# A gated feed-forward kernel: the first body over all eight PSUM banks, three pairs of banks in the second, and the transposes behind h

### What is the reference?

```python
scale = cond @ norm_w.T + 1.0
ms = jnp.mean(x * x, axis=-1, keepdims=True)
h = x * (scale[:, None, :] * jax.lax.rsqrt(ms + EPS))
u = h @ up_w.T
val, gate = jnp.split(u, 2, axis=-1)
h = val * jax.nn.gelu(gate, approximate=False)
hq = act_quant(h)      # round(h * 127 / max|h| of the row), clipped, and divided again
wq = weight_quant(w)   # round(w / mean|w|) clipped to -1..1, and multiplied again
y = hq @ wq.T
return y + x
```

### What was edited?

In the first body TensorE now makes the blocks of one kind for all four tiles before the next kind: eight of the sixteen blocks fill the eight banks without a gelu or an h, and the other eight follow tile by tile as banks come free. In the second body three pairs of banks rotate by a fixed table, and from the third on two, as before. The loads are reordered: the columns of the second row of the first body and all its rows come before the later weight blocks, and one load of inputs goes out on ScalarE's queue. The first `rs` is made by VectorE for all four tiles at once, where GpSimd made it in two chains. ScalarE's and VectorE's work in the first two bodies is written out in a new order. From the third body on, the transpose of the tile before stands behind the second h and the row factors, where it stood ahead of the second h. The first body's third and fourth h lie in parts of the buffers of inputs not yet loaded. The warm-up matmuls are shorter.

```diff
@@ -32,7 +32,7 @@
...
-WARM_UP = 4, 1
+WARM_LONG, WARM_SHORT, WARM_BETWEEN = 4, 5, 3
...
@@ -124,7 +124,12 @@
...
-        first_ps = [[gate_ps[0], val_ps[0], gate_ps[1], val_ps[1]], [setup_ps, spare_ps, y_ps[0], y_ps[1]]]
+        pairs = [(gate_ps[0], val_ps[0]), (gate_ps[1], val_ps[1]), (setup_ps, spare_ps), (y_ps[0], y_ps[1])]
+        SECOND_PAIRS = [(0, 1), (2, 0), (1, 2), (0, 1)]
+        SECOND_FREED = [(5, 6), (7, 9), (10, 11), (12, 13)]
...
@@ -197,10 +202,36 @@
...
+        def freed(i, j, c):
+            if static(i) == 0:
+                return j + 1
+            if static(i) == 1:
+                return SECOND_FREED[j][c]
+            return HALVES * (i * TILES + j - 1) + c + 1
+        def pair(i, j, c):
+            if static(i) == 0:
+                return pairs[j]
+            if static(i) == 1:
+                return pairs[SECOND_PAIRS[j][c]]
+            return pairs[c]
...
@@ -261,23 +294,23 @@
...
-            for k in range(K):
-                sp.dma_start(xt_sb[:, 0, k, 0:TOK], x_cols[0, :, k, 0:TOK]).then_inc(xt_first_loaded[k], 16)
+            sp.dma_start(xt_sb[:, 0, 1, 0:TOK], x_cols[0, :, 1, 0:TOK]).then_inc(xt_first_loaded[1], 16)
             sp.dma_start(up_sb[:, 0, 1, :], up_t[:, 0, 1, :]).then_inc(up_first_loaded[1], 16)
-            sp.dma_start(x_sb[:, 0, :, :], x_rows[0]).then_inc(x_first_loaded, 16)
+            sp.dma_start(xt_sb[:, 0, :, TOK:body_tokens], x_cols[0, :, :, TOK:body_tokens]).then_inc(xt_loaded, 16)
             sp.dma_start(up_sb[:, 1, :, :], up_t[:, 1, :, :]).then_inc(up_loaded[0], 16)
+            sp.dma_start(x_sb[:, 0:ROWS, :, :], x_rows[0:ROWS].rearrange("b p j d -> p b j d")).then_inc(x_loaded, 16)
             sp.dma_start(up_sb[:, 2, :, :], up_t[:, 2, :, :]).then_inc(up_loaded[1], 16)
-            sp.dma_start(x_sb[:, 1, :, :], x_rows[1]).then_inc(x_loaded, 16)
             sp.dma_start(up_sb[:, 3, :, :], up_t[:, 3, :, :]).then_inc(up_loaded[2], 16)
-            sp.dma_start(xt_sb[:, 0, :, TOK:body_tokens], x_cols[0, :, :, TOK:body_tokens]).then_inc(xt_loaded, 16)
+            load_rows(1)
             sp.dma_start(down_sb[:, :, :], down_t).then_inc(down_loaded, 16)
-            load_body(1)
+            load_columns(1)
...
@@ -332,16 +360,11 @@
...
-            pool_wait(sumsq_ready, TILES // 2)
-            rsqrt(0, early, True)
-            pool_wait(sumsq_ready, TILES)
-            rsqrt(1, late, True)
+            pool.wait_ge(rs_ready, 2)
...
@@ -357,36 +380,54 @@
...
+            def first_body():
...
+                def sums_of(tiles, n):
                     for k in range(K):
-                        if n == 0:
-                            pe.wait_ge(xs_hi_ready, k + 1)
-                        if n == 1:
-                            pe.wait_ge(scale_ready, K)
                         pe.wait_ge(up_hi_ready, n * K + k + 1)
                         sums(tiles, n, k, xs_hi, up_hi, k == 0, False)
-                        if n == 0:
-                            pe.wait_ge(xs_first_ready, k + 1)
                         sums(tiles, n, k, xs_lo, up_hi, False, False)
                         pe.wait_ge(up_lo_ready, n * K + k + 1)
                         sums(tiles, n, k, xs_hi, up_lo, False, k == K - 1)
+                for k in range(K):
+                    pe.wait_ge(xs_hi_ready, k + 1)
+                    pe.wait_ge(up_hi_ready, k + 1)
+                    sums((0, 1), 0, k, xs_hi, up_hi, k == 0, False)
+                    pe.wait_ge(xs_first_ready, k + 1)
+                    sums((0, 1), 0, k, xs_lo, up_hi, False, False)
+                    pe.wait_ge(up_lo_ready, k + 1)
+                    sums((0, 1), 0, k, xs_hi, up_lo, False, k == K - 1)
+                pe.wait_ge(xs_ready, 1)
+                sums_of((2,), 0)
+                sums_of((3,), 0)
+                pe.wait_ge(scale_ready, K)
+                for j in range(TILES):
+                    sums_of((j,), 1)
+                for j in range(TILES):
+                    pe.wait_ge(gelu_ready, freed(0, j, 1))
+                    sums_of((j,), 2)
+                    pe.wait_ge(h_ready, freed(0, j, 1))
+                    sums_of((j,), 3)
+                    if j == 2:
+                        pe.wait_ge(ones_ready, 1)
+                        pe.wait_ge(gelu_ready, TILES + 1)
+                        pe.wait_ge(down_sum_ready, 1)
+                        nc.tensor.matmul(gate_ps[0][:, 0:1], ones[:, :], down_sum[:, :], start=True, stop=True)\
+                            .then_inc(down_sum_ps_ready, 1)
...
@@ -435,49 +476,45 @@
...
-            warm_up(WARM_UP[0])
+            warm_up(WARM_LONG, BLOCK)
+            warm_up(WARM_SHORT, P)
...
-                warm_up(WARM_UP[1])
-            first_products()
-            body(0, True, False)
-            body(1, False, False, True)
+            warm_up(WARM_BETWEEN, P)
+            first_body()
+            body(1, False, True)
...
@@ -541,76 +578,94 @@
...
+            def first_body():
+                gelu_half(0, 0, 0)
+                gelu_half(0, 1, 0)
+                high_parts(3)
+                gelu_half(0, 2, 0)
+                gelu_half(0, 3, 0)
+                gelu_half(0, 0, 1)
+                next_squares(0)
+                gelu_half(0, 1, 1)
+                act.wait_ge(down_loaded, 16)
+                nc.scalar.activation(down_round[:, :, :], down_sb[:, :, :], ACT.Abs,
+                                     accum_out=down_sum[:, :]).then_inc(down_sum_ready, 1)
+                gelu_half(0, 2, 1)
+                rounded(0, 0, False)
+                gelu_half(0, 3, 1)
+                act.wait_ge(down_scale_ready, 1)
+                nc.scalar.activation(down_round[:, :, :], down_sb[:, :, :], ACT.Identity,
+                                     scale=down_scale[:, :], bias=round_bias[:, :])\
+                    .then_inc(down_round_ready, 1)
+            def second_tiles():
+                gelu_half(1, 0, 0)
+                rounded(0, 1, False)
+                gelu_half(1, 0, 1)
+                act.wait_ge(down_clip_ready, 1)
+                nc.scalar.activation(down_q[:, :, :], down_round[:, :, :], ACT.Copy, bias=-ROUND)\
+                    .then_inc(down_q_ready, 1)
+                rounded(0, 2, True)
+                gelu_half(1, 1, 0)
+                rounded(0, 3, True)
+                gelu_half(1, 1, 1)
+                rounded(1, 0, True)
...
+            high_parts(0)
+            high_parts(1)
+            act.wait_ge(x_loaded, 16)
+            for j in range(TILES):
+                sum_of_squares(0, j)
+            high_parts(2)
+            first_body()
+            second_tiles()
...
@@ -652,26 +707,47 @@
...
+            def first_rsqrt():
+                v, y, w = ms[:, :], rs_next[:, :], newton[:, :]
+                dve.wait_ge(sumsq_ready, TILES)
+                nc.vector.tensor_scalar(v, sumsq[:, :], 1.0 / D, EPS, ALU.mult, ALU.add).then_inc(ms_ready, 1)
+                dve.wait_ge(ms_ready, 1)
+                nc.vector.tensor_scalar(y.bitcast(I32), v.bitcast(I32), -0.5, RSQRT_SEED, ALU.mult, ALU.add)\
+                    .then_inc(first_rs_step, 1)
+                for n in range(RSQRT_STEPS):
+                    dve.wait_ge(first_rs_step, 3 * n + 1)
+                    nc.vector.scalar_tensor_tensor(w, y, -0.5, y, ALU.mult, ALU.mult).then_inc(first_rs_step, 1)
+                    dve.wait_ge(first_rs_step, 3 * n + 2)
+                    nc.vector.tensor_tensor(w, w, v, ALU.mult).then_inc(first_rs_step, 1)
+                    dve.wait_ge(first_rs_step, 3 * n + 3)
+                    if n == RSQRT_STEPS - 1:
+                        nc.vector.scalar_tensor_tensor(rs[:, :], w, 1.5, y, ALU.add, ALU.mult).then_inc(rs_ready, 2)
...
@@ -735,61 +810,99 @@
...
+            def first_body():
+                h_half(0, 0, 0)
+                low_parts(3)
+                for j in range(1, TILES):
+                    h_half(0, j, 0)
+                h_half(0, 0, 1)
+                row_factors(0, 0)
+                h_half(0, 1, 1)
+                row_factors(0, 1)
+                down_weights_scale()
+                scaled_parts(1, 0, True)
+                h_half(0, 2, 1)
+                row_factors(0, 2)
+                turn_blocks(0, 0, False)
+                h_half(0, 3, 1)
+                row_factors(0, 3)
+                dve.wait_ge(down_round_ready, 1)
+                nc.vector.tensor_scalar(down_round[:, :, :], down_round[:, :, :], ROUND + 1.0, ROUND - 1.0,
+                                        ALU.min, ALU.max).then_inc(down_clip_ready, 1)
                 for j in range(TILES):
-                    t = i * TILES + j
-                    h_half(i, j, 0, first)
-                    if first and j == TILES - 1:
-                        dve.wait_ge(down_round_ready, 1)
-                        nc.vector.tensor_scalar(down_round[:, :, :], down_round[:, :, :], ROUND + 1.0, ROUND - 1.0,
```

(241 more changed lines are left out.)

77 lines of the change are left out of this document (34 added, 43 removed).

### What does the profiler show before the change?

One profiled execution on the slowest core, in us unless ns is written; L12 is line 12 of the kernel. 1 busy time (PEld: TensorE's weight loads), 2 busy tenths in 40 slices (PEclk: granted clock), 3 DMA queues, 4 the chain that ended last, 5 costly groups with the idle time before them and its releaser, 6 DMA issues.

```text
span 220.7 us, 4295 instructions
## 1 busy us (share of the span) xinstructions
PE 212.5 (96%) x1058; PEld 169.2 (77%) x1058; DVE 182.3 (83%) x402; ACT 143.4 (65%) x205; POOL 31.6 (14%) x149
## 2 busy tenths in 40 slices
PE   6889988999999999999999999999999999999995
PEld 3668756788888887888878888788788878878883
DVE  1479779979899898979889797988979798897785
ACT  3278799766864685567855586665855596655531
POOL 1165025000410013000410014000320005000000
PEclk9999999999999999999999999999999999999999
DMA  5995138344494459454665439453594535444533
GB/s 151 285 338 188 49 65 254 89 103 101 114 280 117 101 126 285 90 142 93 219 167 140 95 81 290 95 134 87 130 276 105 123 57 134 92 119 94 135 48 144
DMA packets 74842, 31.65 MB, mean 143 GB/s; under 512 B 64528, under 2 KB 65360, under 8 KB 74704
## 3 DMA queue, kind: packets, MB, share of 16 engines
q1 hardware_dynamic: 74688, 31.28, 53.3%
q10 hardware_dynamic: 144, 0.26, 0.5%
HBM read 19.47 MB, written 12.06 MB: 143 GB/s over the span
## 4 chain that ended last, share of the span: by engine, by line
PE 79%; DVE 6%; ACT 4%; issue 3%; DMA 3%; POOL 2%; SPq 1%; POOLq 0%; ACTq 0%; DVEq 0%
PE gate_ps L395 33%; PE val_ps L395 33%; PE y_ps L421 12%; DMA x_sb<-x_rows 3%; DVE h L665 2%; ACT h_round L531 2%; DVE absmax L674 1%; ACT h_int L540 1%; DVE h_blocks L723 1%; ACT gelu L523 1%; DVE down_round L745 1%; POOL newton L309 1%; POOL newton L311 0%; SPq L271 0%; ACT square L512 0%
## 5 line engine op out<-in xcount | busy, mean ns | idle before, releaser
L523 ACT ACTIVATE gelu<-gate_ps,rs 128x512 f32<-128x512 f32 x62 | 41.5, 674 | 50.0 <-PE gate_ps L395 47.0
L395 PE MATMUL val_ps<-up_hi,xs_hi 128*128 128x512 f32 (+1 forms) x120 | 49.2, 410 | 0.6 <-DVE h L665 0.6
L395 PE MATMUL gate_ps<-up_hi,xs_hi 128*128 128x512 f32 x120 | 47.0, 392 | 1.6 <-DVE xs_lo L638 0.9
L395 PE MATMUL val_ps<-up_hi,xs_lo 128*128 128x512 f32 (+1 forms) x120 | 46.8, 390 | 0.0
L395 PE MATMUL val_ps<-up_lo,xs_hi 128*128 128x512 f32 (+1 forms) x120 | 46.8, 390 | 0.0
L395 PE MATMUL gate_ps<-up_lo,xs_hi 128*128 128x512 f32 x120 | 46.7, 389 | 0.0
L395 PE MATMUL gate_ps<-up_hi,xs_lo 128*128 128x512 f32 x120 | 46.7, 389 | 0.0
L665 DVE TENSOR_TENSOR h<-val_ps,gelu 128x512 f32<-128x512 f32 x61 | 41.3, 677 | 5.6 <-PE val_ps L395 4.6
L531 ACT ACTIVATE h_round<-h,round_bias,quant 128x1024 f32<-128x1024 f32 x30 | 37.4, 1246 | 10.8 <-DVE quant L709 10.0
L723 DVE STREAM_TRANSPOSE h_blocks<-h_int 128x512 int32<-128x512 int32 x30 | 32.8, 1094 | 12.7 <-ACT h_int L540 12.7
L540 ACT ACTIVATE h_int<-h_round 128x1024 bf16<-128x1024 f32 x30 | 40.8, 1361 | 1.0
(11 more groups left out here) (112 smaller groups left out, 189.3 us busy)
## 6 DMA issues: line engine op xcount, KB each, us to landing
block_rows<-h_blocks SPq DMA_DIRECT2D x30, 256.0 KB, 2.0
h_q<-block_rows SPq DMA_DIRECT2D x120, 64.0 KB, 2.7
y_rows<-x_sb SPq DMA_DIRECT2D x15, 256.0 KB, 2.1
x_sb<-x_rows SPq DMA_DIRECT2D x7, 512.0 KB, 4.1
xt_sb<-x_cols SPq DMA_DIRECT2D x7, 512.0 KB, 4.9
up_sb<-up_t SPq DMA_DIRECT2D x3, 512.0 KB, 7.5
down_sb<-down_t SPq DMA_DIRECT2D x1, 1024.0 KB, 9.3
x_sb<-x_rows SPq DMA_DIRECT2D x2, 256.0 KB, 6.9
```

The lines of the kernel that those rows point to most:

```text
L395: mm = nc.tensor.matmul(out[:, 0:columns.stop - columns.start], x_part, up_part[:, n, k, columns], start=(m == 0), stop=(m == len(every) - 1))
L523: nc.scalar.activation(gelu[:, c, :], gate[:, :], ACT.Gelu, scale=rs[:, j:j + 1]).then_inc(gelu_ready, 1)
```

### What were the times without the change?

| | before |
|---|---|
| median of 3 runs (lowest, highest) | 221.23 us (221.16, 221.58) |
| the profiled execution: its time, its span | 222.48 us, 220.7 us |
| busy share of the span: TensorE, VectorE, ScalarE, GpSimd | 96%, 83%, 65%, 14% |
| TensorE busy in 60 to 90, 90 to 120, 120 to 150, 150 to 180, 180 to 210 us | 30.00 us of 30.00 each |
| TensorE busy in 10 to 15, 25 to 30, 30 to 35, 40 to 45 us | 3.40, 4.17, 3.91, 4.71 us of 5.00 |
| TensorE waited in 0 to 50 us for: `up_hi`, `warm`, `xs_lo`, gelu, h, `cond_norm_sb` | 1.6, 1.2, 0.9, 0.8, 0.6, 0.5 us |
| VectorE idle until `h_int` was there, before the transposes at 23.95, 29.68 and 48.36 us | 1.37, 0.94, 1.34 us |
| chain that ended last: TensorE, VectorE, ScalarE, loads, GpSimd | 79%, 6%, 4%, 3%, 2% |
| granted TensorE clock over the 40 slices | 9 (of tenths, 9 is 90% or more) in all |

### Faster or slower?

Slower: a run takes 1.6% more time than it did.

| | before | changed |
|---|---|---|
| median, same set of runs | 221.41 us | 225.21 us (223.44 to 225.88, 4 runs) |
| ratio to before, 95% interval | | 1.0157 (1.0093 to 1.022) |
| span of the profiled execution | 220.7 us | 223.0 us |
| mean granted clock over the span, of the four runs | 1.0 in the profiled one | 0.991, 0.992, 0.985, 0.985 |

A forecast was written before the change was run, and what follows sets the result against it. TensorE is busy throughout from 60 to 210 us, so only the two ends can gain or lose: 221.2 - 1.5 (head) + 2.2 (end) = 221.9, taken as 221.7 us for a possibly larger head gain; range 219.7 to 223.3.

The forecast's parts named there:

- Slower, by a wait at the end: Last body: second tile's transpose starts 3.6 us later, its gathers land near 217.1 us, and the spare_ps product waits; slower 0.48.
- TensorE waits there and everything to the end shifts: about 2.2 us: Last body, at the spare_ps product: the wait for gathers shifts all later work by about 2.2 us, after some allowance.
- A gain of about 1.5 us at the start, limited by a new wait: Head: of 3.8 us idle only about 1.5 us is won; the first body's last down product waits for VectorE's row result.
- The steady bodies cost nothing: Steady bodies: the later transpose costs nothing, since its result is read four tiles later.

### Why was the prediction wrong?

The main cause of the slower kernel (225.21 against 221.41 us) is the transpose moved behind the second h and the row factors. In the kernel before, this move alone made the time 4.2 us longer (226.18 against 221.98 us, ratio 1.0177, interval 1.0134 to 1.022); its trace shows a wait of TensorE of 2.72 us, and 1.68 us more for the matmuls behind it, at half clock. With it undone in the changed kernel the time was that of before (ratio 0.9982, interval 0.9952 to 1.0013).

- **Slower, by a wait at the end: right.** The forecast moved the last body's second transpose by 3.6 us, through its store and gathers, and found 2.2 us of wait for the down product that reads it. The trace has 3.6 us against the neighbouring work and a wait of 2.18 us.
- **"TensorE waits there and everything to the end shifts: about 2.2 us": the step that failed.** The wait was taken as a shift alone. In the changed kernel's trace the granted clock fell as it ended from 1.00 to 0.50 (2.4 to 1.2 GHz), and three groups of matmuls that had taken 0.87, 0.60 and 0.87 us took 1.74, 0.85 and 1.44 us: 1.69 us more. With the wait filled by matmuls on zeros the clock stayed full to the end in the profiled execution, and the product that had taken 1.74 us took 1.05 us, though it still waited for its data; the ratio fell from 1.0157 to 1.0085, about 1.6 us, with intervals that overlap. The term of the sum was 2.2 us; it measured 2.18 + 1.69 = 3.9 us in the profiled execution, and 4.2 us with the move alone.
- **A gain of about 1.5 us at the start, limited by a new wait: right in size, with the wrong limit, and mostly given back.** The limit was put at VectorE's row result, at 56.5 to 57 us. That was done at 54.32 us; the product waited for gathers, queued one tile after the other on SyncE, until 56.69 us. The up block behind it came 1.58 us earlier than before, so the size was right although the reason was not, which is luck. But the forecast again took the wait as nothing but time. With the transposes put back ahead of the second h, the trace shows a wait of 4.03 us there, then granted clock 0.50 from 57 to 60 us and 1.6 us lost; with that wait filled by matmuls on zeros the ratio fell from 0.9982 to 0.9923, 1.3 us. The term was -1.5 us; unfilled the head gave no difference that can be told (ratio 0.9982, 0.9952 to 1.0013), filled -1.6 us (220.36 against 221.98 us; 0.9923, 0.9896 to 0.995).
- **The steady bodies cost nothing: right.** TensorE was busy 30.00 us of each 30 from 60 to 210 us in the changed kernel too.
- **The range was too narrow for this reason.** It counted where the work would lie, and left out that the work behind a gap of TensorE can run at half clock. The Trainium skill says on the page "TensorE: Matmul & The Clock Gate", section "What's actually happening", that half rate is the array's default and activity releases it. The trace agrees, with 0.50 granted behind the 2.18 us wait; that not every wait brings the half rate back is shown by the 3.34 us wait of the same execution, behind which 1.00 stayed.

What is settled less well is the spread of the changed kernel, 223.44 to 225.88 us. Its profiled execution waited 3.34 us in the head and kept full clock there; two others had a mean granted clock of 0.985 in place of 0.991, which by an estimate from these two numbers is (0.991 - 0.985) x 224 / 0.5 = 2.7 us more at half clock, costing 1.3 us. Those two took 225.64 and 225.88 us, the other two 223.44 and 224.79 us, so this second loss is part of the 3.8 us by which the median grew. That the head's wait is where it arose was seen in the kernel with the transposes put back, not in a trace of the changed kernel itself.

### What carries over to other kernels?

Before moving an operation later because its result is needed only a round later, look at the last round, where the distance to its reader is not a round: here one tile's transpose had about 1.4 us of slack at the end (3.6 - 2.2) and was moved by 3.6 us. Price a wait of TensorE as the wait plus what the matmuls behind it lose if the clock falls, here 1.7 us for a wait of 2.2 us. Where such a wait can't be removed at once, matmuls on zeros in a free bank can give that second part back: 1.3 us by the ratios in the head, where the clock then stayed full in all six executions, and about 1.6 us at the end, where it is less certain.

### What was not expected of the hardware?

- The clock does not answer to the length of a wait alone: it fell after 2.18 us of idle TensorE at the end and after 4.03 us in the head with the transposes put back, and did not fall after 3.34 us in the head of the changed kernel. By the stretches it fell near the end of the wait or behind it: about 0.2 us behind the wait of 2.18 us (0.79 in its stretch: 0.42 us at half), 0.8 us behind one of 2.72 us (the transposes moved alone: 0.83 in the stretch from 217 us, the wait ended at 216.84 us), and just as the wait of 4.03 us ended at 56.72 us (0.85 in the stretch from 56 us: 0.30 us at half).
- In the first microseconds the granted clock is shown as 1.00 while the up matmuls start 0.43 us apart, the pace that belongs to 0.50 later on: with the transposes put back they start 0.43 us apart at 59 us under 0.50, and 0.23 us apart under 1.00. There the pace of the matmuls, and not the row, tells the clock: it rose near 9.5 us in the kernel before (starts at 9.04, 9.47, 9.79 and 10.01 us) and near 10.7 us in the changed one (10.71, 10.98 and 11.21 us, behind two matmuls in 0.85 us).
